# Sparse graph attention: deeper buffering of gathered adj columns, and another order of gathers on GpSimd

### What does this kernel compute?

```python
q = query @ Wq.T + bq
k = key @ Wk.T + bk
v = value @ Wv.T + bv
scores = jnp.einsum('nd,md->nm', q, k) / scale
adj_scores = scores * adj_matrix
adj_scores = jnp.where(jnp.abs(adj_scores) < 1e-05, -1000000000.0, adj_scores)
prob = jax.nn.softmax(adj_scores, axis=-1)
x = jnp.einsum('nm,md->nd', prob, v)
return x @ Wm.T + bm
...
x = _layernorm(x + _L0_gnn_ref(...), axis=-1)
```

### What was edited?

adj gets nine places in place of four. The adj gathers of tiles 4 to 8 are issued ahead of the loop, between two loads of adj tiles. In the loop the adj gather of tile t is issued at iteration t - 9 up to tile 17, and at iteration t - 4 from tile 18 on; iterations 9 to 13 issue none. The keys of tile i + 4 are issued first in iteration i, then the values of tile i + 2 (before: i + 3, ahead of the keys), then the adj load and the adj gather. Two value tiles in place of four are gathered ahead of the loop.

```diff
--- before.py
+++ after.py
@@ -40,7 +40,7 @@
 ROOM = SLOTS - 2
 KD = 4
 VD = 4
-AD = 4
+AD = 9
 XB = 4
 YB = 8
 VS = 3
@@ -137,7 +137,7 @@
         keyT_flat = keyT[:, :, :].rearrange("p a k -> p (a k)")
         at_beta, at_rest = (keyT_flat[:, i * 512:(i + 1) * 512].rearrange("p (e k) -> p e k", e=DC) for i in range(2))
         bm_row = score[0:1, 0:D]
-        adj_flat = adj_g[:, :, :, :].rearrange("p b c k -> p (b c k)")
+        adj_flat = adj_g[:, 0:4, :, :].rearrange("p b c k -> p (b c k)")
         wide_q, wide_k = (adj_flat[:, i * 512:(i + 1) * 512].rearrange("p (e k) -> p e k", e=DC) for i in range(2))
         x_buf = sb("x_buf", [P, XB, D])
         y_buf = sb("y_buf", [P, YB, D])
@@ -341,6 +341,10 @@
             ahead = [sqrt_of(i - k) for k in range(1, 4)]
             return ahead[0][0:2] if ahead[0] else ahead[1][2:3] if ahead[1] else ahead[2][3:4]
 
+        def adj_of(i):
+
+            return [t for t in range(AD, T) if i == (t - AD if t < START[2] else t - KD)]
+
         def q_unit(i):
             return AHEAD + i if AHEAD + i < QUNITS else None
 
@@ -446,6 +450,8 @@
 
             def gather_adj(t):
                 b = t % AD
+                if t in START:
+                    pool.wait_ge(index_ready, (START.index(t) + 1) * (2 * CH))
                 if t >= AD:
                     pool.wait_ge(adjT_ps, t - AD + 1)
                 for c in range(CH):
@@ -477,22 +483,27 @@
                 gather_adj(t - 16)
                 pool.wait_ge(v_ps, units)
                 load_adj(t)
-            for i in range(3):
+            for i in range(2):
                 for t in trees_of(i):
                     load_adj(t)
+            for t in range(KD, AD):
+                gather_adj(t)
+            for t in trees_of(2):
+                load_adj(t)
             pool.wait_ge(spare_sb, VD)
             for i in range(VS):
                 pool.wait_ge(v_stored[i], 16 * V_USES[i])
-            for t in range(VD):
+            for t in range(VD - 2):
                 gather_values(t)
             for i in range(T):
-                if i >= 1 and i + VD - 1 < T:
-                    gather_values(i + VD - 1)
+                if i + KD < T:
+                    gather_keys(i + KD)
+                if i + VD - 2 < T:
+                    gather_values(i + VD - 2)
                 for t in trees_of(i + 3):
                     load_adj(t)
-                if i + KD < T:
-                    gather_keys(i + KD)
-                    gather_adj(i + KD)
+                for t in adj_of(i):
+                    gather_adj(t)
 
             with overflow(pool) as n:
                 pool.wait_ge(g_zeroed, 1)
```

### Where does the old version spend its time?

The page is one execution under the profiler, slowest core; times in us unless marked ns, Lnnn a source line. Parts: engine busy times, 40 slices in busy tenths (PEclk is TensorE's granted clock), DMA queues, the critical chain, the costliest instruction groups (busy, mean ns, idle before and its releaser), DMA issues.

```text
span 536.2 us, 5751 instructions
## 1 busy us (share of the span) xinstructions
PE 467.8 (87%) x1556; PEld 254.0 (47%) x1556; DVE 328.5 (61%) x907; ACT 214.9 (40%) x471; POOL 253.8 (47%) x258
## 2 busy tenths in 40 slices
PE   6999999999989489999569889989748979796882
PEld 3444444444434255555246555556424646463551
DVE  0064444896279248898627688978517867343564
ACT  0233312333322034355236256464215537354475
POOL 2010003005710078887765674677773665665500
PEclk9999999999999799999978999999976999989988
DMA  8999997899999859999954599899752765554613
GB/s 324 340 199 251 278 284 164 184 281 295 264 300 248 263 153 235 274 277 236 343 170 134 176 268 281 266 255 282 254 168 63 231 193 159 172 166 117 199 41 146
DMA packets 42037, 119.74 MB, mean 223 GB/s; under 512 B 7109, under 2 KB 11973, under 8 KB 40978
## 3 DMA queue, kind: packets, MB, share of 16 engines
q0 software_dynamic: 19008, 70.59, 53.8%
q1 hardware_dynamic: 15842, 28.92, 15.1%
q10 hardware_dynamic: 7152, 19.83, 10.0%
HBM read 140.62 MB, written 17.83 MB: 295 GB/s over the span
## 4 chain that ended last, share of the span: by engine, by line
PE 34%; DVE 27%; another core or an unknown queue 12%; issue 11%; ACT 7%; DMA 7%; POOL 1%; DVEq 0%; POOLq 0%; ACTq 0%
PE bank L541 10%; PE bank L550 6%; DMA big<-xT 4%; PE bank L666 4%; PE bank L686 3%; PE bank L584 3%; DVE y_buf L1198 3%; DMA big<-adj_tiles 3%; PE bank L598 3%; DVE big L989 2%; DVE stats L1206 2%; DVE score L1172 2%; DVE big L1111 2%; DVE score L1167 2%
## 5 line engine op out<-in xcount | busy, mean ns | idle before, releaser
L550 PE MATMUL bank<-big,M 128*128 128x456 f32 x288 | 127.6, 571 | 9.2 <-DMA big<-xT 8.4
L541 PE MATMUL bank<-y_buf,big 128*128 128x512 f32 x256 | 111.2, 594 | 0.0
L441 POOL DMA_INDIRECT v_g<-table,index x72 | 77.2, 1072 | 67.7 <-issue 30.2
L430 POOL DMA_INDIRECT key_g<-key,index x72 | 76.2, 1058 | 37.7 <-issue 21.0
L666 PE MATMUL bank<-keyT,qT 128*114 128x256 f32 x288 | 74.8, 407 | 12.0 <-issue 10.5
L452 POOL DMA_INDIRECT adj_g<-adj_cols,index x72 | 72.6, 1009 | 22.0 <-issue 21.3
L686 PE MATMUL bank<-v_g,probT 128*114 128x512 f32 x140 | 70.4, 627 | 10.6 <-ACT probT L886 5.7
L421 POOL DMA_DIRECT2D big<-adj_tiles x36 | 20.6, 572 | 123.9 <-PE bank L541 69.8
L989 DVE TENSOR_TENSOR big<-big 128x1824 bf16<-128x1824 bf16 x36 | 39.7, 1102 | 61.3 <-DMA big<-adj_tiles 61.3
L541 PEld LDWEIGHTS bank<-y_buf,big 128*128 128x128 f32 x256 | 48.2, 190 | 59.6 <-issue 59.6
L550 PEld LDWEIGHTS bank<-big,M 128*128 128x128 f32 x288 | 51.8, 198 | 43.3 <-issue 39.7
(11 more groups left out here) (117 smaller groups left out, 542.5 us busy)
## 6 DMA issues: line engine op xcount, KB each, us to landing
big<-adj_tiles POOLq DMA_DIRECT2D x36, 912.0 KB
x_buf<-x SPq DMA_DIRECT2D x36, 256.0 KB
out<-y_buf SPq DMA_DIRECT2D x35, 256.0 KB
big<-valueT ACTq DMA_DIRECT2D x8, 1024.0 KB
big<-xT SPq DMA_DIRECT2D x7, 912.0 KB
table<-qT ACTq DMA_DIRECT2D x5, 1024.0 KB, 19.8
table<-y_buf ACTq DMA_DIRECT2D x3, 1024.0 KB
big<-xT ACTq DMA_DIRECT2D x2, 912.0 KB
```

Source lines behind the costliest of these rows:

```text
L430: pool.indirect_dma_start(key_g[:, b, c, :], None, key, bass.IndirectOffsetOnAxis(index[:, t, c:c + 1], 0), bounds_check=N - 1, oob_is_err ...
L441: pool.indirect_dma_start(v_g[:, b, c, :], None, table, bass.IndirectOffsetOnAxis(index[:, t, c:c + 1], 0), bounds_check=N - 1, oob_is_err ...
L541: mm = nc.tensor.matmul(bank[4 + t % 2][:, :], col_buf[nb % 2][:, d, k * P:(k + 1) * P], G[:, d, :], start=(d == 0), stop=(d == DC - 1))
L550: mm = nc.tensor.matmul(ps[:, 0:QR], M[:, d, a * P:(a + 1) * P], col_buf[nb % 2][:, d, 0:QR], start=(d == 0), stop=(d == DC - 1))
```

### What were the times without the change?

| what | value |
|---|---|
| time, median of 3 runs (lowest to highest) | 534.83 us (531.21 to 540.7) |
| the profiled execution: its time, its span | 538.1 us, 536.2 us |
| TensorE busy (matmuls) | 467.8 us, 87% of the span |
| VectorE busy | 328.5 us, 61% |
| GpSimd busy | 253.8 us, 47% |
| DMA moved | 119.74 MB, mean 223 GB/s |
| granted TensorE clock, mean | 0.954 |

### What was predicted before the run?

The prediction took the loop to be bound by the arrival of gathered columns more than by arithmetic. It summed 3 - 7 + 2 = -2 us, with a further 4 us gained from freed GpSimd time, to about 529 us, range 516 to 542.

### Faster or slower?

Change in run time: +2.9%.

The changed kernel is slower: 550.15 us, median of 10 runs (546.19 to 556.65), against 538.66 us of the kernel before (531.21 to 545.43); the ratio is 1.0288, with a 95% interval of 1.0233 to 1.0344. The ratio compares the fast runs of both kernels alone, while the medians hold slow ones too and would give 1.021. Slower matmuls are not the reason in these two executions: TensorE's matmul time is 462.1 us against 467.8, at a mean granted clock of 0.951 against 0.954.

The account below looks back on a forecast made before the run.

Parts of the forecast that it names:

- held by the arrival of gathered columns more than by arithmetic: In the loop, late gathered columns were said to limit the kernel; an iteration of six gathers takes about 8.9 us.
- eight long waits: Before VectorE's score step in the loop, 41.2 us of waiting, most of it taken for late gathers.
- 3 us of delay: Ahead of the loop, ten adj issues on full DMA engines delay the x and table transfers by 3 us.
- 7 us back near 265 us: Of the 11 us stop there, 7 us return, as what a step needs last is issued 5 to 9 us earlier.
- 4 us from freed GpSimd time in iterations 9 to 13: In those loop iterations, freed GpSimd time gives a further gain of 4 us.
- part of the later stops: From tile 18 on, where keys wait for the index list, some stops were expected to grow by 2 us.
- some 3 us later: From tile 18 on, two value tiles behind the index wait make the next tile's adj come some 3 us later.
- way to slower: Values behind the index wait and fuller DMA before the loop lengthen stops after 337 us by over 12 us: 547 us.

Follow-up runs that it names:

- order alone: Kernel before with keys issued first, then values of tile i + 2, two value tiles ahead of the loop; adj as before: 557.39 us, ratio 1.0443.
- adj part alone: Kernel before with nine adj places, five adj tiles gathered ahead, none in iterations 9 to 13; value and key order as before: 534.2 us, ratio 0.9976.

### Why was the prediction wrong?

It forecast 529 us, a slight gain; the kernel took 550.15 us against 538.66 us, slower by a ratio of 1.0288.

- **The main cause, which no step of the prediction had.** While GpSimd issues gather after gather, TensorE's finished matmuls can be reported many microseconds late (up to 17.3 us in the changed kernel), and the reports come through when GpSimd pauses. The old order made GpSimd wait, at the start of each iteration, for the value matmul of the tile before. The new order asks at that place only for older work, so GpSimd runs about one iteration further before it stops, and a stop of TensorE lasts longer. Behind the last index list, that of tiles 30 to 35, it issues 18 gathers without a break, 23.1 us, in place of 10 in 12.6 us; the key transposes of tile 29 end at 466.12 us and ScalarE learns of them at 478.53; tiles 27 to 30 take 41.0 us in place of 29.8. With the wait for the value matmul put back as one line, and all else as changed, the kernel took 536.55 us and those tiles 30.9 us. The new order alone took 557.39 us, the adj part alone 534.2 us (the kernel before: 534.32 us beside them).
- **That the loop is "held by the arrival of gathered columns more than by arithmetic"** failed. VectorE's eight long waits before its score step were taken for late gathers; seven of them, 40.3 of 41.2 us, end with a late report of TensorE's score matmuls. With adj's rows moved from GpSimd's queue to SyncE's, the same bytes and DMA engines busier than before (share 0.80 against 0.76), the kernel took 492.5 us against 542.95 us, one run each.
- **"3 us of delay"** ahead of the loop, for the ten adj gathers issued there, had its size: the first value gather went out 2.5 us later and the first score came 3.9 us later.
- **7 us back near 265 us and 4 us from freed GpSimd time in iterations 9 to 13** came to 11 us; the stretch from tile 0 to 17 was 8.5 us quicker. The 7 us came out by luck: VectorE's wait there fell from 11.83 to 3.99 us, but it was a wait for a late report and not for a gather. Issuing keys earlier did not bring the gain: the adj part alone was 6.4 us quicker in that stretch, the order alone 2.0 us slower. In iterations 9 to 13 GpSimd issues four gathers, needs less than a step, and pauses after each.
- **That "part of the later stops" grows "by 2 us"** was the term that was mis-sized, and with it the sum: the stretch from tile 17 to 30 grew by 17.5 us in the profiled execution, of which 7.5 us came back by tile 35. The step behind the term, adj "some 3 us later" behind the list, was right: TensorE waits 3.3, 2.1 and 1.8 us for late adj gathers there, and not at all before. But the larger part, 11.2 us from tile 27 to 30, has no such wait; it is the stop of the late reports. The prediction's way to slower, 547 us, named the stops that grew and put them down to values held up behind the list and to fuller DMA before the loop. Neither is the main cause: the values stay there with the one wait added, and the loss falls from 2.9% to 1.0%; the early adj gathers alone cost nothing (534.2 us).

Left open: what in the chip ties TensorE's reports to GpSimd's issuing, and why a late spell starts where it does. The changed kernel issues without a pause from 213.7 us on, and the first report that is over a microsecond late comes at 277 us; behind the last list, from 452.9 us on, the first comes at 462.8 us. With the adj gathers taken away GpSimd issued for 33.6 us without a pause and no report was late. The 1.0% that stays with the wait added was not traced; the late adj gathers stay with it, 7.1 us in all. The SyncE loads read consecutive rows, the gathers scattered ones, so that the exact gain of moving them is not known, nor how much of it is GpSimd's own time.

### What carries over to other kernels?

A longer look-ahead on GpSimd's gather queue is not free, even where most gathers land in time: each wait that is taken out of the queue also takes out a pause, and here TensorE's reports needed the pauses (536.55 us with one wait more, 550.15 us without). When a profile shows an engine idle for a matmul that ended long ago, look at what GpSimd issues at that time, and count its gathers against the length of a step: six at 1.3 us and a load filled a step of 8.1 us, while four left room, and the kernel took 42 to 52 us less (single runs).

### What did the runs show of the hardware that was not expected?

TensorE's semaphore updates can trail the end of its matmuls by far: in the kernel before by up to 19.2 us (list matmuls that ended at 386.06 us, reported at 405.22 us), while VectorE's and ScalarE's updates never trailed by a microsecond in the loop. The matmuls themselves had been done: after that report the next ones, of the probability transposes and of four 456-column matmuls, came within 0.11 us, where four such matmuls took 1.70 us (from 384.03 us). Within a spell the reports come far apart: both halves of tile 22's key transposes and its adj transposes ended between 383.5 and 384.2 us and were reported at 396.73, 399.55 and 402.35 us, two gathers apart.

Taking two gathers of six out of an iteration changed the whole: 482.08 us without them and 492.5 us with their rows fetched by SyncE, against 534.32 and 542.95 us. Of the reports on record in the loop 48 of 201 had been over a microsecond late; 1 of 217 and 3 of 213 were then.
